# Looking up the destination logits of a graph attention layer with one product of 24 columns per tile instead of three of 8

## What was changed

The three parts of the table lie side by side for each block, so one product of 24 columns per tile gives all three. VectorE adds them while it takes them out of PSUM, by a reduction in place of the copy. Each product now opens and closes its own sum. In the sort, the rows are loaded in two halves, one issued by SyncE and one by ScalarE, and what used them waits for both.

```diff
@@ -752,15 +752,24 @@
             psF = [banks(nc, st2, f"psFS{k}", [P, 4 * P]) for k in (0, 1)]
             s_sd, s_link, s_hi, s_flat, s_copied, s_lines = (
                 sem(k) for k in ("s_sd", "s_linkHS", "s_hiS", "s_flatS", "s_copiedS", "s_linesS"))
+            def sorted_half(engine, k):
+                cut = slice(k * (NT // 2), (k + 1) * (NT // 2))
+                engine.dma_start(sd[:, cut, :], E.sd.rearrange("p (t f) -> p t f", f=E.RD)[:, cut, :]).then_inc(s_sd, 16)
+
             with nc.Block() as block:
                 @block.sync
                 def _(sp):
-                    sp.dma_start(sd[:, :, :], E.sd.rearrange("p (t f) -> p t f", f=E.RD)).then_inc(s_sd, 16)
-                    sp.wait_ge(s_sd, 16)
+                    sorted_half(sp, 0)
+                    sp.wait_ge(s_sd, 32)
                     for k, lines in enumerate((E.line_src, E.line_dst)):
                         sp.wait_ge(s_copied, k + 1)
                         sp.dma_start(lines.rearrange("o (c t) e -> t (o c) e", c=4), flat[:, k]).then_inc(s_lines, 16)
                     sp.wait_ge(s_lines, 32)
+
+                @block.scalar
+                def _(act):
+                    sorted_half(act, 1)
+                    act.wait_ge(s_sd, 32)
 
                 @block.tensor
                 def _(pe):
@@ -777,7 +786,7 @@
                     link(nc.vector.memset(loS[:, NT:], -1.0))
                     link(nc.vector.memset(E.loD[:, NT:], -1.0))
                     link(nc.vector.memset(E.srcI[:, NT:], 0))
-                    dve.wait_ge(s_sd, 16)
+                    dve.wait_ge(s_sd, 32)
                     link(nc.vector.tensor_copy(ki[:, :], sd[:, :, 1]))
                     split_keys(nc, link, E.keyD[:, :], ki[:, :], hiS[:, 0:NT], E.loD[:, 0:NT], ti[:, :])
                     link(nc.vector.tensor_scalar(ti[:, :], ki[:, :], P - 1, None, ALU.bitwise_and))
@@ -1551,7 +1560,7 @@
         lg = tmp("lg", [P, NT, H])
         line = tmp("line", [P, 2, GS, P], BF16)
         ohT = tmp("ohT", [P, 2, GS, P], BF16)
-        er = tmp("er", [P, 3, E.NB2, H], BF16)
+        er = tmp("er", [P, E.NB2, 3, H], BF16)
         er1 = tmp("er1", [P, E.NB2, H])
         val = tmp("val", [P, UW, WIN, P])
         nodes_i = tmp("nodes_i", [P, BK * (E.NK + 1)], I32)
@@ -1660,13 +1669,13 @@
             def _(pe):
                 def er_group(it, par):
                     blocks = eight_blocks(nc, PE, E.blkD, it * 2 + par, E.NB2)
-                    out = psR[:, par * GS * H:(par + 1) * GS * H].rearrange("p (t h) -> p t h", h=H)
+                    out = psR[:, par * GS * 3 * H:(par + 1) * GS * 3 * H].rearrange("p (t c) -> p t c", c=3 * H)
                     pe.wait_ge(s_ohT, nth(it, par))
                     pe.wait_ge(s_erc, nth(it, par))
                     for j in range(GS):
-                        for k in range(3):
-                            last_ = nc.tensor.matmul(out[:, j], ohT[:, par, j], er[:, k, bass.ds(blocks[j], 1), :],
-                                                     start=(j == 0 and k == 0), stop=(j == GS - 1 and k == 2))
+                        last_ = nc.tensor.matmul(out[:, j], ohT[:, par, j],
+                                                 er[:, bass.ds(blocks[j], 1), :, :].rearrange("p b k h -> p b (k h)"),
+                                                 start=True, stop=True)
                     last_.then_inc(s_er, 1)
 
                 def softmax(c):
@@ -1858,8 +1867,9 @@
 
                 def er_out(it, par):
                     dve.wait_ge(s_er, nth(it, par))
-                    nc.vector.tensor_copy(lg[:, group(it, par), :],
-                                          psR[:, par * GS * H:(par + 1) * GS * H].rearrange("p (t h) -> p t h", h=H)).then_inc(s_erc, 1)
+                    nc.vector.tensor_reduce(lg[:, group(it, par), :],
+                                            psR[:, par * GS * 3 * H:(par + 1) * GS * 3 * H].rearrange("p (t k h) -> p t h k", k=3, h=H),
+                                            AXX, ALU.add).then_inc(s_erc, 1)
 
                 def er_in(it, par, ahead):
                     dve.wait_ge(s_line[par], 16 * it + 16 * ahead + 16)
@@ -1869,10 +1879,10 @@
                 dve.sem_inc(s_erc, 1)
                 dve.wait_ge(s_fold, 1)
                 ps = psX[0][:, 0:E.NB2 * H].rearrange("p (b h) -> p b h", h=H)
-                link(nc.vector.tensor_copy(er[:, 0], ps))
-                link(nc.vector.tensor_tensor(er1[:, :, :], ps, er[:, 0], ALU.subtract))
-                link(nc.vector.tensor_copy(er[:, 1], er1[:, :, :]))
-                nc.vector.tensor_tensor(er[:, 2], er1[:, :, :], er[:, 1], ALU.subtract).then_inc(s_erA, 1)
+                link(nc.vector.tensor_copy(er[:, :, 0], ps))
+                link(nc.vector.tensor_tensor(er1[:, :, :], ps, er[:, :, 0], ALU.subtract))
+                link(nc.vector.tensor_copy(er[:, :, 1], er1[:, :, :]))
+                nc.vector.tensor_tensor(er[:, :, 2], er1[:, :, :], er[:, :, 1], ALU.subtract).then_inc(s_erA, 1)
                 for par in (0, 1):
                     er_in(0, par, 0)
                 with dve.Fori(0, NG // 2) as it:
```

## The program it belongs to

```python
feat = (x @ fc_w.T).reshape(n, nh, dh)                 # nh = 8 heads
el = jnp.einsum('nhd,hd->nh', feat, attn_l)
er = jnp.einsum('nhd,hd->nh', feat, attn_r)
e = jax.nn.leaky_relu(el[src] + er[dst], NEG_SLOPE)    # er[dst] is the lookup that is changed
emax = jax.ops.segment_max(e, dst, num_segments=n)
ez = jnp.exp(e - emax[dst])
denom = jax.ops.segment_sum(ez, dst, num_segments=n)
alpha = ez / denom[dst]
msg = alpha[:, :, None] * feat[src]
rst = jax.ops.segment_sum(msg, dst, num_segments=n)
```

## Where the time went without the edit

| | us |
|---|---|
| profiled execution | 3231.14 |
| its span | 3229.2 |
| TensorE busy | 2138.4 (66%) |
| VectorE busy | 1724.2 (53%) |
| GpSimd busy | 1309.2 (41%) |
| lookup loop of the second layer | 2034 to 2267 |
| first softmax chunk starts | 2283.71 |
| chunks 1, 2, 3 and 4 start | 2390.75, 2512.7, 2611.90, 2683.13 |
| last window ends, dense part begins | 2840 |
| load of the sorted rows, issue to landing | 20.6 |

### One profiled run, no edit

One profiled execution on the slowest core, in us unless ns is written; L12 is line 12 of the kernel. 1 busy time (PEld: TensorE's weight loads), 2 busy tenths in 40 slices (PEclk: granted clock), 3 DMA queues, 4 the chain that ended last, 5 costly groups with the idle time before them and its releaser, 6 DMA issues. The chain is left out here.

```text
span 3229.2 us, 50774 instructions
## 1 busy us (share of the span) xinstructions
PE 2138.4 (66%) x14115; PEld 1469.7 (46%) x14116; DVE 1724.2 (53%) x3728; ACT 556.9 (17%) x1233; POOL 1309.2 (41%) x1330
## 2 busy tenths in 40 slices
PE   7756666661767777737746562677467366978996
PEld 3444333341444444436636332455356355864333
DVE  5666666663566666648866626111665566643001
ACT  4613323320111111113300020000000000012221
POOL 2017777773577777730000000677377760000000
PEclk9975555555686666655559655555555555579997
DMA  9951111112333333325508300544243341210000
GB/s 144 282 134 42 37 40 39 40 39 102 103 100 99 100 99 102 101 85 160 152 32 277 87 0 0 116 122 109 60 103 100 84 87 38 70 40 1 0 0 10
DMA packets 142892, 269.12 MB, mean 83 GB/s; under 512 B 50561, under 2 KB 57481, under 8 KB 142714
## 3 DMA queue, kind: packets, MB, share of 16 engines
q1 hardware_dynamic: 83466, 162.05, 18.0%
q0 software_dynamic: 50944, 90.02, 12.2%
q10 hardware_dynamic: 8432, 16.46, 1.4%
HBM read 176.41 MB, written 93.58 MB: 84 GB/s over the span
## 5 line engine op out<-in xcount | busy, mean ns | idle before, releaser
L1606 POOL DMA_INDIRECT y_g<-table,srcI x440 | 433.7, 986 | 402.8 <-POOLq L2678 220.9
L912 POOL DMA_INDIRECT by_src<-payS,RS_row x440 | 437.0, 993 | 203.6 <-issue 135.5
L2611 POOL DMA_INDIRECT by_dst<-payD,RD_row x416 | 404.0, 971 | 192.5 <-issue 128.1
L1709 PE MATMUL y_ps<-rows,y_val 128*128 x1248 | 285.6, 420 | 56.0 <-DVE y_val L1845 50.8
L1709 PEld LDWEIGHTS y_ps<-rows,y_val 128*128 128x128 f32 x1248 | 272.0, 330 | 91.2 <-issue 91.2
L838 PE MATMUL psKV<-scratch,ohDT 128*128 x1320 | 181.4, 281 | 79.2 <-DVE payS L886 79.2
L1845 DVE SCALAR_TENSOR_TENSOR y_val<-y_nodes,keyD,y_lg 128x128 f32 x624 | 171.5, 346 | 103.0 <-issue 103.0
L1668 PE MATMUL y_psR<-y_er,y_ohT 128*128 x1320 | 172.6, 186 | 62.9 <-DVE y_ohT L1866 60.5
L838 PEld LDWEIGHTS psKV<-scratch,ohDT 128*128 128x128 bf16 x1320 | 136.3, 104 | 140.7 <-issue 105.5
L2047 PE MATMUL d_ps<-d_hn,d_w1T 128*128 128x448 f32 x448 | 183.4, 555 | 17.7 <-ACT d_hn L2092 17.7
L1668 PEld LDWEIGHTS y_psR<-y_er,y_ohT 128*128 128x128 bf16 x1320 | 137.2, 104 | 98.7 <-issue 67.8
(11 more groups left out here) (563 smaller groups left out, 4242.8 us busy)
## 6 DMA issues: line engine op xcount, KB each, us to landing
by_src<-unset POOLq DMA_DIRECT2D x8, 3770.0 KB
l_rows<-by_src SPq DMA_DIRECT2D x58, 520.0 KB, 3.5
a_rows<-by_src SPq DMA_DIRECT2D x58, 520.0 KB, 4.5
rows<-by_dst_h SPq DMA_DIRECT2D x78, 292.0 KB
by_dst_h<-y_g ACTq DMA_DIRECT2D x55, 292.0 KB, 2.3
RS_line<-line_src SPq DMA_DIRECT2D x57, 256.0 KB, 3.4
lineD<-line_dst SPq DMA_DIRECT2D x57, 256.0 KB, 3.4
y_line<-line_dst SPq DMA_DIRECT2D x57, 256.0 KB, 3.2
```

Of the source, the lines that this page charges most:

```text
L912: nc.gpsimd.indirect_dma_start(out=E.ss_rows, out_offset=bass.IndirectOffsetOnAxis(ap=R.row[:, par, j:j + 1], axis=0), in_=pay[:, par, j, ...
L1606: nc.gpsimd.indirect_dma_start(out=g[:, par, j, :], out_offset=None, in_=E.table1, in_offset=bass.IndirectOffsetOnAxis(ap=E.srcI[:, i * GS ...
L1709: nc.tensor.matmul(psA[u][:, bass.ds(at[WIN + j], 1), 0:V], val[:, u, j], rows[:, u, bass.ds(at[j], 1), 0:V], start=False, stop=False)
L2611: nc.gpsimd.indirect_dma_start(out=E.sd_rows, out_offset=bass.IndirectOffsetOnAxis(ap=R.row[:, par, j:j + 1], axis=0), in_=pay[:, par, j, ...
```

## Timing with the edit

The kernel now needs 1.4% less time.

The changed kernel takes 3187.36 us (median of 4, 3180.16 to 3190.06) against 3231.39 us for the kernel before (median of 4, 3229.1 to 3235.17). The ratio is 0.9859, with a 95% interval of 0.984 to 0.9878: 44 us, or 1.4%, faster. The span of the profiled execution goes from 3229.2 to 3186.0 us, 43.2 us less.

The account below looks back on a forecast made before the run. The gather, not the lookup, was taken to set the gain: 48.5 us from the vanished hold, less 2 or 3 us, with 0 for the halved load. Sum: 3230.3 - 46 = 3184 us, range 3175 to 3197.

Parts of the forecast that it names:

- The loop gives back some 105 us: Second layer's destination lookup: 2.3 us a round instead of 4.24, about 127 us instead of 233.
- Most of that can't reach the end: Softmax chunks: the first could start near 2178 instead of 2283.71, but needs 16 gathered groups, there at 2197.
- The hold of 48.5 us vanishes, less 2 or 3 us for gathers that now run beside the windows: GpSimd's gather, second layer: all behind chunk 2 moves by 48.5 us, less 2 or 3 us.
- The halves of the load count 0: Load of sorted rows, 20.6 us for 7.7 MB: two halves on two queues count 0, within 2 us.
- The way to be slower: First 41 gathered groups: line transfers or reduction slow each by over 1.2 us, about 3245 us; chance of slower 0.02.

Follow-up runs that it names:

- a run with the loop at 121.4 us: Changed kernel with each product of 24 columns issued twice, 16 a group: 3207.23 us, ratio 0.9867 to the kernel before.

## Afterwards

### Why the prediction was right

**The main cause.** The lookup of the destination logits was shortened by 111 us, and the kernel became 44 us faster, because the end of the second layer hangs on the third softmax chunk, and that chunk waits for the forty-second gathered group in both kernels. Of that group's schedule the shorter lookup changed one thing. The first chunk starts 82.4 us earlier, so ScalarE isn't stuck in front of that chunk's rescaling until the four gather buffers are full, and GpSimd's gather no longer stands still for 48.5 us. The forty-second group is taken at 2469.35 instead of 2512.39 us, and everything behind it moved by 43 us. The wait of VectorE for gathered groups rose from 17.3 to 75.9 us, where most of the loop's other savings went. With half the gather left out of both kernels, the same change is worth 104 us.

**"The loop gives back some 105 us": right, 111 us.** A round was put at 2.3 us and the loop at 127. It took 121.3 us, 2.2 us a round. The products' 1.1 us a round and the reduction's extra 0.1 us were right (1.12 us, and 0.36 instead of 0.22). Why eight products take 1.1 us was not asked, and it matters: with each product issued twice the sixteen took 1.13 us, and with two products at addresses of their own they took 2.11 us. The pace is 130 ns for each product with an address worked out at run time, whether all products have 8 columns, all 24, or 16 and 8 in turn. So two thirds of the products' time in a round went because 880 of 1320 address operations went, not because columns were packed. The row of such an operation lists 46 ns; what fills the rest of the 130 isn't shown. The Trainium skill (TensorE: Matmul & The Clock Gate, section "Back-to-back issue gap") gives one spacing for all products of 1 to 64 columns, about 60 cycles in a table for 2.4 GHz. The trace agrees that width hardly counts here between 8 and 24 columns, but not on the size: at the granted clock of 0.50 (1.2 GHz) 60 cycles would be 50 ns, an estimate from that page's figure, and the products with an address each stand 130 ns apart.

**"Most of that can't reach the end": right, and shown from both sides.** A loop made 56 us longer, by two products per tile, left the gain where it was within the measurement (ratio 0.9876 to the kernel before, with an interval of 0.9859 to 0.9892, against 0.9867 for a run with the loop at 121.4 us; the dense part starts at 2817.2 and 2817.5 us in the two). A gather of half the size let everything through: the loop saved 104.7 us there, and the kernel 104.

**"The hold of 48.5 us vanishes, less 2 or 3 us for gathers that now run beside the windows": the sizes right, the reason for the 2 or 3 us not shown.** It was worked out as 46 us. The sum of the trace is 48.5, less 3.1 (41 steps from group to group of 10.350 instead of 10.275 us), less 2.4 because the first group was taken at 2045.0 instead of 2042.6 us: 43.0 us, and the spans differ by 43.2. The 3.1 us are not the doing of the shorter lookup or of its denser line transfers. With the old lookup and only the first chunk's rescaling moved, the hold was down to 3.8 us and the steps beside it took 10.36 us, just as long. So they seem to come with the end of the hold, whatever ends it; whether the windows cause them stays open, and that the forecast had this size is in part luck. The 2.4 us have grown before the second layer, 1.1 of them before the sorted rows are loaded. They are within the spread of the kernel before, whose runs lie between 3229.1 and 3235.2 us, and no part of the change was shown to cause them.

**The hold and the loop are not separate gains.** Without the hold but with the long loop (ScalarE's rescaling of the first chunk put seven groups later in its order) the kernel gained 26 us, not 43: the third chunk could then start only when the second was done. The shorter lookup gives both, the gather without the hold and the two chunks ahead done in time. Of the 26 us, 17.3 are the wait for the gather, as forecast. The other 9.0 had been missed: VectorE's wait for the rescaled chunk fell from 12.5 to 3.5 us. Nothing of the prediction hung on it, since the changed kernel still waits 15.0 us there.

**"The halves of the load count 0": right by the traces.** VectorE waited 19.97 us for two loads and 19.79 us for one. The Trainium skill says that the issuing engines share the same 16 DMA engines, and that issuing from several saves only the time of the issue (DMA: Bandwidth & Descriptors, section "Issuing engines are not separate DMA queues"). The trace agrees: the wait for the rows did not shrink, and an issue took 0.34 to 0.38 us. No run had the halves alone, but the stretch from this issue to the first product of the lookup loop is hardly longer with them: 1257.7 to 1260.9 us in three runs with one load, 1259.5 to 1261.5 us in four with halves.

**The way to be slower did not come.** It was a gather slowed by over 1.2 us a group, by denser line transfers or by the reduction. (That much would only have used up the gain: 3245 us would take (3245 - 3184)/41 = 1.5 us a group.) Lines at nearly twice the rate did load the DMA engines more: their busy share in the loop went from 0.47 to 0.66. The gather did not take 1.2 us a group more, but 0.07, and not even that in the loop: the first 13 groups, which cover the changed loop, were taken 10.37 us apart before and 10.38 after. The loop itself now waits 31.0 us for the lines of keys. A line is asked for two rounds ahead; two rounds took 8.5 us before and take 4.4 now, while a line's median time from issue to landing went only from 3.2 to 3.6 us. So most of that wait seems to come of the shorter rounds and not of crowding. How short a round could be with lines loaded earlier was not tried.

### What to carry to other kernels

Before counting a shortened stage, list what else the next stage waits for and when that is due; here the third chunk's gathered rows capped 111 us of savings at 43. Look as well for an engine that does in order both "release a buffer" and "wait for the slow stage": its wait stops the engine that feeds it. Here that hold, 48.5 us, was nearly all that a stage shortened by 111 us could give back. Small products with an address from a register cost per address, not per column, in this kernel (8 to 24 columns at a granted clock of 0.50), so put side by side what one address can fetch.

### What the runs showed of the hardware

- TensorE's pace for small products in this loop followed its register operations. At a granted clock of 0.50, 24 products with 24 such operations took 3.16 us, 16 with 16 took 2.11 us, 8 with 8 took 1.12 us, and 16 products with 8 operations took 1.13 us. From one product to the next that is about 130 ns with an operation each, and about 63 ns on average where a pair shares one.
- The 16 weight loads of that last case are listed at 110 ns each, yet all 16 pass in 1.03 us. The durations of single rows overlap there and don't add up to the pace.
- GpSimd's indirect transfers kept their pace in the lookup loop, 10.37 and 10.38 us from one group of 8 to the next over the first 13 groups, while the busy share of the DMA engines there rose from 0.47 to 0.66.
